# A side job of TensorE before or behind the second projection of a step

## What was changed

In the second half of each step the side job now stands before the second projection. Every instruction and every wait is kept; `side(2 * s)` and the first projection keep their order.

```diff
                         turn_probs(b, 2 * s + 1)
                     if s == 0 and b.static and b.number() == -1:
                         pe.wait_ge(w_lo, 2)
+                    side(2 * s + 1)
                     if nxt.exists():
                         project_qk(nxt, 2 * s + 1)
-                    side(2 * s + 1)
```

## The computation

```python
x = x + _layernorm(_L0_attn_ref(_layernorm(x), W_in, b_in, W_out, b_out))
x = x + _layernorm(_L0_ffn_ref(_layernorm(x), ...))

def _L0_attn_ref(x, W_in, b_in, W_out, b_out):      # 16 heads of 64
    proj = x @ W_in.T + b_in
    ...
    q = _rope(q, sin, cos)
    k = _rope(k, sin, cos)
    att = jnp.einsum('bhqd,bhkd->bhqk', q, k) * scale
    att = jax.nn.softmax(jnp.where(mask, att, -inf), axis=-1)
    y = jnp.einsum('bhqk,bhkd->bhqd', att, v)
    return y.transpose(0, 2, 1, 3).reshape(b, t, H * VD) @ W_out.T + b_out
```

## Baseline

| | |
|---|---|
| median of 3 runs | 1845.5 us (1841.54 to 1847.04) |
| profiled execution | 1845.42 us, span 1843.6 us |
| PE / DVE / ACT / POOL busy, whole span | 92% / 78% / 62% / 51% |
| PE busy from 100 to 1050 us (attention part) | 904.59 of 950 us |
| DVE / ACT / POOL busy there | 757.47 / 703.19 / 624.24 us |
| additions of the swapped half by GpSimd there, eight a row | 226, so 28 rows |
| granted TensorE clock there | 1.00 |

### Profiler output for the unedited kernel

The page is one execution under the profiler, slowest core; times in us unless marked ns, Lnnn a source line. Parts: engine busy times, 40 slices in busy tenths (PEclk is TensorE's granted clock), DMA queues, the critical chain, the costliest instruction groups (busy, mean ns, idle before and its releaser), DMA issues. The chain is left out here.

```text
span 1843.6 us, 51382 instructions
## 1 busy us (share of the span) xinstructions
PE 1689.9 (92%) x16578; PEld 1420.5 (77%) x16594; DVE 1440.9 (78%) x4986; ACT 1150.2 (62%) x3347; POOL 941.0 (51%) x1255
## 2 busy tenths in 40 slices
PE   5899999999999999999999984699999999999997
PEld 4677777777777777777777773588888888888886
DVE  5787778878778787787787863789888888888884
ACT  3677677777777777777777772355554455555552
POOL 3666666666666666666666661323333333433322
PEclk9999999999999999999999997799999999999998
DMA  5222223223223223232232220000010000000000
GB/s 180 72 70 74 73 73 77 74 69 82 70 74 78 73 76 76 68 82 69 74 79 73 72 55 29 13 2 19 24 31 19 19 19 19 19 19 18 19 17 20
DMA packets 104696, 100.00 MB, mean 54 GB/s; under 512 B 20706, under 2 KB 70755, under 8 KB 104291
## 3 DMA queue, kind: packets, MB, share of 16 engines
q1 hardware_dynamic: 103680, 96.79, 20.5%
q10 hardware_dynamic: 866, 1.26, 0.2%
HBM read 22.47 MB, written 8.39 MB: 17 GB/s over the span
## 5 line engine op out<-in xcount | busy, mean ns | idle before, releaser
L294 POOL TENSOR_TENSOR qk<-turned_ab,swapped_b 128x512 f32<-128x512 f32 x256 | 326.9, 1277 | 391.4 <-DMA swapped_b<-turned_ab 338.7
L370 ACT ACTIVATE probs<-scores,neg_max 128x256 f32<-128x256 f32 (+1 forms) x1024 | 424.1, 436 | 81.4 <-DVE neg_max L488 81.3
L488 DVE CUSTOM_DVE_ANT_0 scores<-scores,mask_sb 128x256 f32<-128x256 f32 (+1 forms) x1024 | 329.4, 394 | 160.1 <-PE scores L630 157.1
L477 DVE SCALAR_TENSOR_TENSOR turned_ab<-qk_p,bqk_sb,turn_sb 128x512 f32<-128x512 f32 x512 | 359.7, 744 | 55.5 <-PE qk_p L593 43.4
L357 ACT ACTIVATE probs_T<-turned_p 128x768 f32<-128x768 f32 x256 | 212.5, 830 | 184.2 <-PE turned_p L641 182.8
L593 PE MATMUL qk_p<-x_hl,w_hl 128*128 128x256 f32 x1536 | 254.6, 302 | 38.2 <-DVE turned_ab L477 31.4
L593 PEld LDWEIGHTS qk_p<-x_hl,w_hl 128*128 128x128 f32 x1536 | 201.7, 192 | 89.2 <-DVE turned_ab L477 62.5
L1204 PEld LDWEIGHTS down<-w_sb,mid 128*128 128x128 f32 x2048 | 248.1, 192 | 10.3
L968 ACT ACTIVATE mid<-up 128x512 f32<-128x512 f32 x256 | 149.4, 606 | 168.1 <-PE up L1195 162.9
L1204 PE MATMUL down<-w_sb,mid 128*128 128x128 f32 x2048 | 250.0, 275 | 0.0
L641 PE MATMUL turned_p<-ident,probs 128*128 128x128 f32 x1536 | 216.6, 277 | 32.1 <-POOL probs L304 25.1
(11 more groups left out here) (114 smaller groups left out, 2694.3 us busy)
## 6 DMA issues: line engine op xcount, KB each, us to landing
swapped_b<-turned_ab SPq DMA_DIRECT2D x1024, 64.0 KB, 2.0
x_in<-in_x SPq DMA_DIRECT2D x32, 128.0 KB, 2.1
x_res<-in_x SPq DMA_DIRECT2D x32, 128.0 KB, 2.3
x<-x_new SPq DMA_DIRECT2D x32, 128.0 KB, 1.9
xb<-x SPq DMA_DIRECT2D x16, 256.0 KB, 3.3
xr<-x SPq DMA_DIRECT2D x16, 256.0 KB, 3.1
out<-fin SPq DMA_DIRECT2D x64, 64.0 KB, 1.8
w_sb<-in_w SPq DMA_DIRECT2D x2, 1024.0 KB, 8.9
```

The costliest lines, as they stand in the source:

```text
L294: pool.tensor_tensor(qk[row.parity][:, side, 2 * j:2 * j + 2, :], turned_ab[n % 4][:, 0, :, :], swapped_b[n % 4][:, :, :], ALU.add).then_i ...
L370: last = act.activation(probs[u % 4][:, h, at:at + keys], scores[u % 2][:, h, at:at + keys], ACT.Exp, scale=-1.0, bias=neg_max[u % 4][:, t ...
L477: last = dve.scalar_tensor_tensor(out=turned_ab[n % 4][:, :, c, :], in0=part, scalar=bqk_sb[:, col:col + 1], in1=turn_sb[:, side, :, :], o ...
L488: last = dve.tensor_tensor_reduce(s, s, mask_sb[:, COLS - keys:COLS], -1.0, 3.0e38, ALU.add, ALU.min, neg_max[u % 4][:, t, h:h + 1])
```

## On the chip

Slower: a run takes 0.65% more time than it did.

The changed kernel took 1855.86 us (median of 7 runs, 1852.56 to 1860.44), the kernel before on the same chip 1845.5 us (median of 7 runs, 1841.54 to 1847.04): ratio 1.0065, 95% interval 1.0049 to 1.0081. It is slower by 10.4 us, less than the 20.5 us forecast. The profiled execution took 1857.03 us with a span of 1855.2 us.

A forecast was written before the change was run, and what follows sets the result against it. TensorE was taken to bound the attention part. Terms 0.35 + 0.7 - 0.33 = 0.7 us a row over 32 rows, about 22 us less something at the loop's ends, gave 1866 us; range 1850 to 1880 us.

The forecast's parts named there:

- TensorE sets the pace: Attention part: TensorE is busy 95% of the time; the change removes no work there, only turns its idle time into work or makes more.
- The third step loses 0.35 us: Third step: `out1`, now ahead, must wait until `side_p` is emptied, about 504.5, though TensorE is ready at 503.72; loses 0.35 us.
- The tail of the projection: Second projection's turn, swap, addition, scaling after the third step: later, so the transposes needing them stall TensorE another 0.7 us.
- The 4.1 us counted for the swap: Time assumed for the swap after the second projection's turn, before the addition; used to place the next transposes near 515.7.
- The value jobs' own shift of the tail: The `v` jobs ahead of the second projection shift its tail by under 1 us, which the stall before them absorbs.
- 0.33 us a row is won: Second projection's wait for the turn that empties `qk_p`: 0.33 us won, in the second step, out of 0.82 us a row.
- Taking 32 such rows: Attention loop: 0.7 us a row lost over 32 rows, about 22 us less something at the ends of the loop.
- The way named to the other side: Swap's tail has slack in most rows, waits won in three of four steps: 0.4 us a row, 1833 us; faster: chance 0.1.

## Afterwards

### Why the prediction was right in direction and too large

The main cause of the loss is a chain that leaves TensorE and comes back. With the side job ahead, the second projection of the third step ends later, and so do its turn, its swap by DMA and the addition of the swapped half. GpSimd's scaling of the probabilities that TensorE transposes next stands behind that addition. TensorE waits 0.67 us for it once a row, and the fourth step, from the start of its first scores to those of the first step, grows from 7.86 us to 8.64 us. (Step lengths here are those of regular rows, between 330 and 1040 us; even and odd rows differ a little and are averaged.) With GpSimd scaling first and adding afterwards, the fourth step took 7.86 us with the change and without it, and the change cost nothing: 1836.43 us with it and 1836.12 us without. The side job is still ahead in that kernel and the projection and its turn still come late, so a delay through VectorE or SyncE alone is ruled out. This chain is shown, not only argued. Its net price is smaller than 0.78 us, because TensorE, held up there, no longer waits in the first step, which shrinks by 0.43 us.

- **TensorE sets the pace, and nothing is removed.** Right: the time moved with TensorE's waits, while VectorE's idle time only went from the maxima (160.1 to 49.3 us) to the turn (55.5 to 160.5 us).
- **The third step loses 0.35 us, since the output projection must wait for the emptying of its bank.** Right: it waited 0.77 us where the projection had waited 0.43 us, and the step grew by 0.33 us in every kernel with that job ahead.
- **The tail of the projection makes the next step's last transposes wait 0.7 us.** Right in mechanism and nearly in size: 0.67 us idle on the matmul row, 0.78 us in the length of the step. The 4.1 us counted for the swap measured 4.10 us.
- **The value jobs' own shift of the tail is absorbed.** Right for the whole change: the first step's transposes no longer waited for GpSimd. It holds only because of the stall ahead. With the job ahead in all steps but the third, the same transposes waited 0.74 us.
- **0.33 us a row is won, all in the second step.** This is the term that was mis-sized: the first and second step together won 0.67 us. The first won 0.43 us, booked at nothing. With the job ahead in the third step alone the first step still shrank from 8.13 us to 7.71 us, so this is not a gain of the new order in it. TensorE, held up once, comes late enough for the work it used to wait for. The prediction used that relief to cancel a new stall, and forgot to take the old one off.
- **Within the second step** the 0.33 us was itself too small, and a counter-term was missing. The step before and after, on TensorE, and between them the weight loads (PEld) of the second projection before:

```profile
523.51 1.58 PE L630 MATMUL scores<-qk 64*128 64x256 f32 x16
...
527.75 0.87 PE L641 MATMUL turned_p<-ident,probs 128*128 128x128 f32 x6 [0.30 <-POOL probs L304]
528.95 0.97 PE L593 MATMUL qk_p<-x_hl,w_hl 128*128 128x256 f32 x6 [0.33 <-DVE turned_ab L477]
...
531.55 0.82 PE L641 MATMUL turned_p<-ident,probs 128*128 128x128 f32 x6
```

```profile
528.95 0.77 PEld L593 LDWEIGHTS qk_p<-x_hl,w_hl 128*128 128x128 f32 x6 [0.57 <-DVE turned_ab L477]
```

```profile
525.04 1.58 PE L630 MATMUL scores<-qk 64*128 64x256 f32 x16
...
529.62 0.87 PE L641 MATMUL turned_p<-ident,probs 128*128 128x128 f32 x6 [0.65 <-POOL probs L304]
...
532.83 0.82 PE L641 MATMUL turned_p<-ident,probs 128*128 128x128 f32 x6
```

From its middle transposes to the next ones it was 3.80 us before (527.75 to 531.55) and 3.21 us after (529.62 to 532.83), a gain of 0.59 us. The matmul row of the projection showed 0.33 us idle, but the row of its weight loads 0.57 us for the same wait. Of this gain 0.34 us was lost again ahead of the middle transposes (4.24 us from scores to transposes before, 4.58 us after), which wait for GpSimd's scaling: TensorE had caught up in the first step and now reached that chain earlier. Two other kernels agree: with the job ahead in the third step alone, where the first step shrinks too, the middle transposes again come 4.6 us after the scores; with the job ahead in all steps but the third, where the first step doesn't shrink, they come after 4.15 us, and the second step wins 0.70 us.

So a regular row grew by 0.33 + 0.78 - 0.67 = 0.44 us in place of 0.7 us. Taking 32 such rows was a second, smaller error: they would make 14 us, and 10.4 us was measured, and in the two traces the first rows, up to about 265 us, gained 1.6 us instead of losing. What happens in them was not followed. The way named to the other side, that the tail had slack in most rows, didn't happen in the change as made. In part it is real: leaving the third step alone and putting the job ahead in the others made the kernel faster, 1835.08 us beside 1840.1 us (ratio 0.9971, interval 0.9958 to 0.9985). There the second step won 0.70 us and the fourth lost nothing, but the first lost 0.49 us to the same kind of stall.

### What to carry to other kernels

Before reordering two jobs on the engine that sets the pace, follow the one that is put back through every engine until it returns, and look at the in-order stream where its product is taken in: here it wasn't the delayed data that TensorE missed, but other data queued behind it. When a stall is added to such a loop, take off the stalls behind it that it makes unnecessary, and add those that an engine meets when it has caught up; a sum of single waits misses such effects: here 0.33 us a row was booked where 0.67 us was won. The distance from one group to its next occurrence shows the price, where the idle time on one row, matmul or weight load, can show only part of it; if neighbouring passes differ, average over both kinds before comparing.

### What the runs showed of the hardware

Most of the time from a turn to its swapped half is not in moving the bytes: from 543.59 to 547.66 us in the changed kernel, the stretch of one such swap, the 16 DMA engines were busy 26% of the time, 1.1 us. Four DMAs of 64 KB took SyncE 2.41 us to issue, one after another at 0.59 us each (median of their records), and each landed 2.0 us after its issue; together 4.10 us passed between the turn and the addition. The Trainium skill, page "DMA: Bandwidth & Descriptors", section "Anatomy of one DMA — SWDGE (gpsimd) path", gives about 2.0 us of fixed time for a DMA on the path through GpSimd. The landing here agrees, though these go through SyncE. The same page of the Trainium skill, section "Issuing engines are not separate DMA queues", says that the time to initiate a DMA is usually small beside the DMA. These four differ, and the measurement decides: 0.59 us each beside 2.0 us to landing, and in series, so that the last is issued 1.8 us after the first.
